# Layer-norm constants moved from GpSimd to VectorE, and the mask operation moved behind the root

### What is the reference?

```python
def _layernorm(x, axis=-1, eps=1e-5):
    m = jnp.mean(x, axis=axis, keepdims=True)
    v = jnp.var(x, axis=axis, keepdims=True)
    return (x - m) / jnp.sqrt(v + eps)

def gnn(x, mask, Wv, bv, Wk, bk, Wq, bq, Wo, bo):
    v, q, k = relu(x @ Wv + bv), relu(x @ Wq + bq), relu(x @ Wk + bk)
    scores = jnp.einsum('bnh,bmh->bnm', q, k)
    att = softmax(scores * mask - NEG * (1.0 - mask), axis=2)
    return relu(einsum('bnm,bmh->bnh', att, v) @ Wo + bo)

x = x + gnn(_layernorm(x), adj, ...)
x = x + moe(_layernorm(x), router_w, w1, b1, w2, b2)   # 8 experts, top 2
```

### What does the change do?

`var_eps` (variance plus epsilon) and `neg_mean` are computed by VectorE at the end of `norm_stats`, after a wait for bn_aggr, and no longer by GpSimd in `root`; GpSimd's power and product stay. The wait for the buffers' last use moves with them, from before bn_aggr to before the two new operations. One wait in `root` is written without its increment. On GpSimd the negated mask for graph g+1 is made after the wait for x1 and after the root of norm 1, instead of before both.

```diff
--- before.py
+++ after.py
@@ -394,12 +394,9 @@
 
                     wait_apart(pool, var_ready[n], g + 1)
                     if not (isinstance(g, int) and g == 0):
-                        wait_apart(pool, read, g)
-                    pool.tensor_scalar(var_eps[n][:], mv[n][:, :, 1], 1.0, EPS, ALU.mult, ALU.add)
-                    pool.tensor_scalar(neg_mean[n][:], mv[n][:, :, 0], -1.0, 0.0, ALU.mult, ALU.add).then_inc(root_step[n], 1)
-                    wait_apart(pool, root_step[n], 2 * g + 1)
+                        pool.wait_ge(read, g)
                     pool.tensor_tensor(rstd[n][:], var_eps[n][:], minus_half[:], ALU.pow).then_inc(root_step[n], 1)
-                    pool.wait_ge(root_step[n], 2 * g + 2)
+                    pool.wait_ge(root_step[n], g + 1)
                     pool.tensor_tensor(norm_bias[n][:], neg_mean[n][:], rstd[n][:], ALU.mult).then_inc(rstd_ready[n], 1)
 
                 def apply2(g, q, pair):
@@ -454,10 +451,11 @@
                     elif not first:
                         base(g - 1, q)
                     if not last:
-                        neg_of_mask(g + 1)
                         wait_apart(pool, x1_ready, 2 * g + 2)
                     if load_after:
                         root("1", g + 2, xn_ready)
+                    if not last:
+                        neg_of_mask(g + 1)
 
                 graph(0, 1, 0, first=True)
                 graph(1, 0, 0)
@@ -643,12 +641,15 @@
                     for t in range(T):
                         i = dve.bn_stats(st[n][:, t, :], src[:, t, :])
                     i.then_inc(stats_step[n], 1)
-                    wait_apart(dve, stats_step[n], g + 1)
-                    if not first:
-                        wait_apart(dve, rstd_ready[n], g)
+                    wait_apart(dve, stats_step[n], 2 * g + 1)
                     for t in range(T):
                         i = dve.bn_aggr(mv[n][:, t, :], st[n][:, t, :])
-                    i.then_inc(var_ready[n], 1)
+                    i.then_inc(stats_step[n], 1)
+                    if not first:
+                        dve.wait_ge(rstd_ready[n], g)
+                    dve.wait_ge(stats_step[n], 2 * g + 2)
+                    dve.tensor_scalar(neg_mean[n][:], mv[n][:, :, 0], -1.0, None, ALU.mult)
+                    dve.tensor_scalar(var_eps[n][:], mv[n][:, :, 1], EPS, None, ALU.add).then_inc(var_ready[n], 1)
 
                 def stats1(g, first=False):
                     dve.wait_ge(xnorm_loaded, 16 * g + 16)
```

### What did one profiled run look like?

How to read it: one execution, slowest core, us unless ns; L and a number is a source line. 1 busy time by engine, 2 the same in 40 slices (tenths; PEclk the granted TensorE clock), 3 DMA queues, 4 the chain that set the end, 5 groups by cost and what they waited for, 6 DMA issues and landing times. The chain is left out here.

```text
span 1473.1 us, 38104 instructions
## 1 busy us (share of the span) xinstructions
PE 1381.6 (94%) x9726; PEld 1242.7 (84%) x9727; DVE 1192.9 (81%) x3608; ACT 975.5 (66%) x2002; POOL 1020.4 (69%) x1079
## 2 busy tenths in 40 slices
PE   5999999999999999999999997499999999999991
PEld 4888888888888888888888886399999999999991
DVE  5889999999999998998998896687777776766671
ACT  4676666666757757656666664377777777777770
POOL 3446666656656666666665675788888888888886
PEclk9999999999999999999999999599999999999996
DMA  7624334334433433433433432399888888888875
GB/s 240 220 99 150 129 123 140 134 128 134 139 129 126 152 116 131 159 116 129 158 119 119 143 123 83 121 185 149 150 148 150 147 142 142 144 140 142 146 108 64
DMA packets 146291, 203.10 MB, mean 138 GB/s; under 512 B 14326, under 2 KB 103305, under 8 KB 146249
## 3 DMA queue, kind: packets, MB, share of 16 engines
q0 software_dynamic: 52560, 75.73, 28.8%
q1 hardware_dynamic: 93508, 126.77, 27.9%
q10 hardware_dynamic: 182, 0.15, 0.0%
HBM read 110.12 MB, written 92.48 MB: 138 GB/s over the span
## 5 line engine op out<-in xcount | busy, mean ns | idle before, releaser
L1297 POOL DMA_INDIRECT out_rows<-y,token x270 | 423.8, 1570 | 89.7 <-issue 44.9
L433 POOL DMA_INDIRECT rows_dram<-rows,slot x256 | 258.3, 1009 | 101.0 <-issue 101.0
L512 ACT ACTIVATE qk_hi<-bank,bias_qkv 128x512 fp32r<-128x512 f32 x128 | 88.3, 689 | 163.0 <-PE bank L1015 162.6
L1432 PE MATMUL bank<-xT_hi,now 128*128 128x256 f32 x540 | 164.0, 304 | 0.0
L1432 PE MATMUL bank<-w_hi,h_hi 128*128 x540 | 152.5, 282 | 0.0
L1434 PE MATMUL bank<-xT_hi,now 128*128 128x256 f32 x540 | 152.5, 282 | 0.0
L1433 PE MATMUL bank<-w_lo,h_hi 128*128 x540 | 152.0, 282 | 0.0
L1433 PE MATMUL bank<-xT_lo,now 128*128 128x256 f32 x540 | 152.0, 282 | 0.0
L398 POOL TENSOR_SCALAR var_eps<-mv 128x4 f32<-128x4 f32 x64 | 12.6, 197 | 200.9 <-DVE x L894 108.5
L1434 PE MATMUL bank<-w_hi,h_lo 128*128 x540 | 151.6, 281 | 0.0
L1013 PE MATMUL bank<-v_hi,w_hi 128*128 128x256 f32 x512 | 148.1, 289 | 0.0
(11 more groups left out here) (213 smaller groups left out, 4835.8 us busy)
## 6 DMA issues: line engine op xcount, KB each, us to landing
xrow<-rows_dram SPq DMA_DIRECT2D x135, 272.0 KB, 3.4
adj_t<-in_adj SPq DMA_DIRECT2D x32, 1024.0 KB, 5.7
x_norm<-in_x SPq DMA_DIRECT2D x32, 512.0 KB, 3.8
x_res<-in_x SPq DMA_DIRECT2D x32, 512.0 KB
out_rows<-x SPq DMA_DIRECT2D x32, 512.0 KB, 2.9
out_rows<-y,token POOLq DMA_INDIRECT x270
w_lo<-in_L_ffn_w SPq DMA_DIRECT2D x16, 256.0 KB, 6.1
rows_dram<-rows,slot POOLq DMA_INDIRECT x256, 2.4
```

The lines of the kernel that those rows point to most:

```text
L433: pool.indirect_dma_start(rows_dram, bass.IndirectOffsetOnAxis(ap=slot[:, q, k, t:t + 1], axis=0), rows[:, q, t, :], None).then_inc(scatte ...
L1297: pool.indirect_dma_start(out, bass.IndirectOffsetOnAxis(ap=token[:, s, t:t + 1], axis=0), y[:, s, t, :], None, compute_op=ALU.add).then_i ...
L1432: pe.matmul(dst, a_hi, b_hi, start=start, stop=False)
```

### How fast was the old version?

| | |
|---|---|
| median of 3 runs | 1475.2 us (1474.79 to 1477.46) |
| the profiled execution | 1474.79 us, span 1473.1 us |
| busy share of the span | PE 94%, PEld 84%, DVE 81%, ACT 66%, POOL 69% |
| granted TensorE clock, mean | 0.982 |
| 100 to 400 us, busy | PE 297.01, DVE 273.62, ACT 205.30, POOL 190.98 us |
| 400 to 700 us, busy | PE 297.12, DVE 271.06, ACT 198.09, POOL 194.29 us |
| 940 to 1460 us, busy | PE 487.37, DVE 366.40, ACT 371.19, POOL 429.10 us |

### Did it help?

New time over old: 1.0243, so slower.

| | before | after |
|---|---|---|
| median | 1475.63 us (4 runs, 1474.79 to 1477.46) | 1511.76 us (4 runs, 1510.57 to 1512.83) |
| ratio | | 1.0243, 95% interval 1.0225 to 1.0261 |
| profiled execution, span | 1474.79 us, 1473.1 us | 1515.0 us, 1513.3 us |
| PE busy, 100 to 400 us | 297.01 us | 283.51 us |
| PE busy, 400 to 700 us | 297.12 us | 281.57 us |

The kernel is 36.1 us slower. The clock is the same (0.982 and 0.980). The first phase has all of it: the first block of the experts is loaded at 942.3 us in the profiled execution before and at 982.6 us in the one after, and from there to the last block it is 472.0 and 471.4 us. A graph took 27.9 us (from one bn_aggr of norm 1 at 601.66 us to the next at 629.58 us), and now takes 29.25 us (`neg_mean` of norm 1 at 597.97 and 627.22 us).

What follows compares the result with a forecast made beforehand. The prediction took TensorE to bound the attention phase, waiting at the scores for VectorE's qk_lo. It added 1.4 us per graph over 29 graphs, 40 us, with the expert phase untouched: 1475 + 40 = 1515 us, range 1474 to 1532.

Steps and rivals of the forecast that it cites:

- That VectorE could be held by GpSimd: Attention phase: GpSimd's mask holds VectorE's two new operations until it ends, 1.5 us, as a residual and small cast were held.
- That the mask would be just ahead of the new operations: Norm 2: mask runs about 1.9 to 3.85 us after x1, VectorE's new operations start at 2.3 to 2.4, just inside.
- The size at TensorE: Scores, waiting for qk_lo: 1.4 us per graph over 29 graphs, 40 us.
- the work of the new operations, with their wait: VectorE, each of two norms: a wait for bn_aggr (0.28 us) and two 128x4 operations, together about 0.4 us.
- the residual's 0.50 us given back: VectorE's first residual: no longer held by GpSimd's mask, 0.69 us instead of 1.19, giving back 0.5 us.
- VectorE's small waits: VectorE before the scores: some of the delay falls into these waits, leaving 1.4 us per graph at TensorE.
- The way to the other side: New operations not held: 1472 us with freed residual and earlier xn2, or 1482 us; faster by over 0.2% had chance 0.13.

### Why the forecast of 1515 us held, and which of its terms did not

**The main cause.** The forecast said that GpSimd's mask operation, moved behind the root, would hold VectorE's new operations and that TensorE would pay for it. It does. The change costs 36.1 us (1475.6 to 1511.8) because GpSimd's mask operation now runs just when VectorE does its two new 128x4 operations of norm 2. In the changed kernel the mask starts at 604.38 us and ends at 606.29; VectorE's `neg_mean` starts at 604.72 and ends at 606.31, 1.59 us for what takes 0.17 us in the same graph at norm 1. Everything behind it on VectorE is late by that, above all the low halves of q and k, for which TensorE waits before the scores: 44.9 us over 27 graphs, against 5.5 us before. With the mask kept off norm 2 by one wait, and the adjacency load issued after the scatters, the same operations took 0.17 us each and the kernel 1476.0 us. With only the load moved it stayed at 1511.7 us. So, with the load behind the scatters in both, the hold is worth about 36 us.

**That VectorE could be held by GpSimd** was read from the kernel before, where a residual of two SBUF inputs took 1.19 us instead of 0.69 and a small cast 0.39 us instead of 0.17, each ending with or shortly after an operation of GpSimd. This held. With the mask cut into four instructions `neg_mean` took 0.31 us. The Trainium skill, page "SBUF — State Buffer", section "SBUF: two separate sides", says that a VectorE instruction in a 2-port mode, or one with two inputs in SBUF beside a GpSimd instruction that reads SBUF, shares a pair of ports with GpSimd, and that whichever of the two starts first gets the pair "for the whole instruction". The traces agree in the length: 1.59 us behind an instruction of 1.91 us, 0.31 us behind the first of four, each to the end of that instruction. In which mode the small operations ran, no trace shows.

**That the mask would be just ahead of the new operations** was the risky step: it came from adding up rows, with the mask expected 1.9 us and the operations 2.3 to 2.4 us after x1 (the attention's output with the residual added). Measured: the mask 1.74 us and `neg_mean` 2.08 us after x1. The mask came 0.16 us earlier than forecast and the operations 0.2 to 0.3 us, so the order held by 0.34 us. That is a narrow margin. A cast of the kernel before that started 0.11 us after an operation of GpSimd (596.49 us) was not held, though by the recorded starts it came second:

```profile
596.60 0.17 DVE L753 CAST slot<-slot_f 128x8 uint32<-128x8 f32 x1
```

The same cast was held where it started 0.20 us after one, so some 0.23 us less might have been enough to lose the effect. With the mask back in its old place it caught norm 1's operations instead (0.92 us), and the kernel took 1489.9 us.

**The size at TensorE** was forecast as 1.4 us per graph, 40 us in all, and measured as 36.1 us, 1.2 us per graph. The total is so near in part by luck: two terms below it were too large, with opposite signs, and hid each other. The forecast put the work of the new operations, with their wait, at 0.4 us for each norm. It was 0.16 us at norm 1 (from the first statistics to the next operation 2.09 us, where it was 1.93), and 0.22 us at norm 2 in the kernel whose mask waits for VectorE, so that nothing is held there (2.20 us, where it was 1.98), since the idle time in front of bn_aggr fell from 0.26 or 0.28 to 0.15 us at the same time. So `qk_lo` came 1.62 us later after x1 and not 1.9; with the residual's 0.50 us given back and norm 1's 0.16 us, VectorE's chain grew by about 1.3 us and not by 1.8. Then the forecast let VectorE's small waits swallow 0.4 us of it. They swallowed next to nothing: TensorE's wait at the scores grew from 0.29 us (before, at 613.76 us) to 1.64 us (after, at 611.12 us) in one graph of each trace, as much as the chain.

**The way to the other side was incomplete.** The forecast said that without a hold the kernel would end at 1472 to 1482 us. With both edits, without a hold and with the load out of the way, the kernel took 1476.0 us, inside that. The work of the operations themselves costs 10.3 us of it, 0.36 us per graph where the forecast had 0.2 to 0.3: the same kernel with the operations left on GpSimd, and so without the mask's wait for them, took 1465.7 us. But the forecast left out that a later mask makes the scatters behind it later. The kernel before with only the mask moved took 1490.3 us, and the changed kernel with its mask held back until after norm 2 took 1516.6 us. There GpSimd waited 49.3 and 81.4 us for scatters to land that are issued next to the 1 MB load of the next adjacency, and TensorE waited 24.8 and 34.2 us for GpSimd. GpSimd's addition behind them (`base`) was late as well and held one VectorE instruction at norm 1 or the first residual, which then took 1.5 to 2.4 us, in 15 and 21 graphs. Issuing the load after the scatters took the first to 1465.7 us and the second to 1476.0 us. Both went with that one edit, so how the loss divides between the wait for the scatters and the hold by `base` was not measured. In the changed kernel itself this wait does not appear. The load is issued when VectorE has masked the scores, and the hold makes the scores late, so the load comes 1.7 us after the end of the last scatter's instruction:

```profile
615.55 0.96 POOL L430 DMA_INDIRECT rows_dram<-rows,slot  x1 [0.30 <-issue]
```

```profile
618.17 0.37 SPq L330 DMA_DIRECT2D adj_t<-in_adj  x1
```

That is why removing the hold alone gave nothing back.

The Trainium skill, page "DMA: Bandwidth & Descriptors", section "Queues, rings and completion order", says that each DMA engine takes packets in turn from the queues that have work. The runs agree in that a scatter and a load of different queues delay each other: from the end of the last scatter's instruction to the release it was 5.4 us with the load beside it and 1.8 us with the load behind it, and the load itself took 5.8 us at the median beside the scatters and 5.0 us behind them.

**What did not cause it.** VectorE's added work by itself is not the loss: the kernel that does all of it, but with the new operations not held, took 1476.0 us, 36 us less than the changed kernel. It is not free either, as said: 10.3 us against the like kernel without it, about as much as the mask's place and the later load give back (1474.9 to 1465.7 us). The clock was 0.980 against 0.982.

**Left open.** Whether another form of the two operations, one that reads or writes PSUM, escapes the hold was not tried. How the 9 us gained by the moved mask with the load behind the scatters (1465.7 against 1474.9 us) divide between the two edits was not measured, since the kernel before with the later load alone was not run; there GpSimd waited for its scatters only once, 2.5 us.

### What carries over to other kernels?

When a small operation goes to VectorE, or a large one of GpSimd changes its place, lay both timelines over each other: what counts is not the length of the small operation but how much of GpSimd's instruction is left when it starts, and whether a wait of the bounding engine ends right behind it. An operation moved later on one engine also moves the DMAs issued behind it; look at which large load of another queue they then meet. If removing the suspected cause gives nothing back, read the waits again before dropping the theory: here a second wait stood right behind the first, and both had to go.

### What did the runs show of the hardware beyond the forecast?

The small operations are held also by GpSimd's two-input addition: with the mask after norm 2, `var_eps` of norm 1 took 2.38 us beside a `base` of 2.40 us. Operations that read PSUM ran beside the mask unchanged: in the kernel with only the mask moved, `qk_lo` took 1.26 us for two in the stretch in which the mask ran, while `shifted`, with two SBUF inputs, took 0.55 us instead of 0.19. Not every VectorE instruction with its data in SBUF is held: in the changed kernel a reciprocal of 128x4 took 0.17 us, as elsewhere, at 595.95 us, inside a `base` that ran from 594.33 to 596.74; and the four statistics of norm 1, which started inside it at 596.03, took 1.38 us, no more than the 1.41 us of norm 2. And GpSimd's indirect DMA instructions took up to 1.28 us instead of 0.96 in stretches in which VectorE added the mask (two SBUF inputs); no run took one of them apart from the other, so this is a coincidence in time and not shown as a cause.
